# GpSimd makes the third context chunk's low parts and the second batch's query parts ahead of the near columns' comparisons

## What was changed

GpSimd's `pool_split(pool, 3)` goes ahead of `pool_near(pool, 0)`, and in its place stands a wait for the eight normalized tiles of x. For the second batch `pool_query_hi` goes ahead of `pool_near`. In `lead`, four of the last chunk's eight comparisons stand ahead of the last query product instead of behind it.

```diff
--- before.py
+++ after.py
@@ -196,7 +196,7 @@
     lead = ([K0, K1, TURN[0], V0, QUERY[0]] + NEARK + [K10, K11, ("mask", 0)]
             + mixed([V10, V11, NEARQ[0], K20, NEARQ[1], V20, NEARQ[2], K21, NEARQ[3]], maxima(1))
             + mixed([V21, K30, V30, K31, V31, TURN[1], TURN[2], QUERY[1]], maxima(2))
-            + mixed([QUERY[2], TURN[3], TURN[4], QUERY[3]], maxima(0)) + mixed([QUERY[4]], maxima(3)))
+            + mixed([QUERY[2], TURN[3], TURN[4], QUERY[3]], maxima(0)) + maxima(3)[0:4] + QUERY[4:5] + maxima(3)[4:8])
     SHIFT = [(0, 0, "S", i) for i in range(2)]
     ahead = [use for use in lead if len(use) == 2]
 
@@ -696,8 +696,9 @@
         pool_mask(pool, 0)
         pool_query_hi(pool, 0)
         pool_split(pool, 2)
+        pool_split(pool, 3)
         pool_near(pool, 0)
-        pool_split(pool, 3)
+        pool.wait_ge(xn_ready, NT)
         pool_query_lo(pool, 0)
         pool.wait_ge(ql_ready, 1)
         for i in range(2):
@@ -705,8 +706,8 @@
             pool.wait_ge(k2_set, i + 3)
         pool_split(pool, 4)
         pool_mask(pool, 1)
+        pool_query_hi(pool, 1)
         pool_near(pool, 1)
-        pool_query_hi(pool, 1)
         pool.wait_ge(pro_full, len(ahead))
         pool.memset(V[1][:, :, :, DK:DK + 1], 1.0).then_inc(ones_set, 1)
         for g in range(FIRST, NKT * B):
```

## The computation

```python
def _L0_xattn_ref(src, dst, mask, Wq, Wk, Wv, Wo, rel_bias):   # src = context, dst = layernorm(x)
    q = (dst @ Wq.T).reshape(B, T_q, H, D_K)                    # H = 16, D_K = 16
    k = (src @ Wk.T).reshape(B, T_k, H, D_K)
    v = (src @ Wv.T).reshape(B, T_k, H, D_K)
    scores = jnp.einsum('bqhd,bkhd->bhqk', q, k)
    bias = rel_bias[:, rp_bucket]                               # differs only in the near columns
    scores = jnp.where(mask, scores + bias[None], -1000000000.0)
    attn = jax.nn.softmax(scores, axis=-1)
    out = jnp.einsum('bhqk,bkhd->bqhd', attn, v).reshape(B, T_q, H * D_K)
    return out @ Wo.T
x = x + _L0_xattn_ref(ctx_1024, _layernorm(x, axis=-1), mask, ...)
x = x + _L0_attn_ref(_layernorm(x, axis=-1), ...)
x = x + _L0_ffn_ref(_layernorm(x, axis=-1), ...)
```

## Baseline

| | |
|---|---|
| time, median of 3 runs | 1330.42 us (1326.41 to 1333.34) |
| profiled execution, time | 1327.74 us |
| profiled execution, span | 1326.0 us |
| mean granted TensorE clock | 0.992 |
| TensorE matmul busy | 1280.7 us (97%) |
| VectorE busy | 969.7 us (73%) |
| ScalarE busy | 823.0 us (62%) |
| GpSimd busy | 639.5 us (48%) |

### Its profile

One profiled execution on the slowest core, in us unless ns is written; L12 is line 12 of the kernel. 1 busy time (PEld: TensorE's weight loads), 2 busy tenths in 40 slices (PEclk: granted clock), 3 DMA queues, 4 the chain that ended last, 5 costly groups with the idle time before them and its releaser, 6 DMA issues.

```text
span 1326.0 us, 35964 instructions
## 1 busy us (share of the span) xinstructions
PE 1280.7 (97%) x14430; PEld 1107.6 (84%) x14430; DVE 969.7 (73%) x2499; ACT 823.0 (62%) x1549; POOL 639.5 (48%) x507
## 2 busy tenths in 40 slices
PE   9699999999999999999999999979999999999997
PEld 8488988988988898898898887768788888888885
DVE  7766677677676667757767754779888888888888
ACT  6267767767767767777777676756544444444443
POOL 4553333442443434333344213643376777777764
PEclk9899999999999999999999999999999999999999
DMA  5243233223223323323322235100101101110000
GB/s 171 60 120 79 68 79 86 75 65 85 77 71 92 76 72 85 79 68 80 86 73 66 68 76 168 67 1 1 64 1 64 65 22 43 65 64 1 1 1 32
DMA packets 72101, 86.73 MB, mean 65 GB/s; under 512 B 19600, under 2 KB 59264, under 8 KB 70656
## 3 DMA queue, kind: packets, MB, share of 16 engines
q1 hardware_dynamic: 71568, 84.31, 23.4%
q10 hardware_dynamic: 368, 0.14, 0.0%
HBM read 55.04 MB, written 3.15 MB: 44 GB/s over the span
## 4 chain that ended last, share of the span: by engine, by line
PE 79%; DVE 9%; issue 5%; POOL 4%; ACT 3%; POOLq 0%; ACTq 0%; DVEq 0%
PE ps L1865 12%; PE ps L1832 11%; PE ps L372 11%; PE ps L381 8%; PE ps L438 8%; PE ps L387 7%; PE ps L423 7%; PE ps L424 6%; DVE kHL L503 3%; POOL f_acc L1691 1%; ACT kHL L463 1%; PE ps L394 1%; DVE ps L512 1%; PE ps L1844 1%; PE ps L404 1%
## 5 line engine op out<-in xcount | busy, mean ns | idle before, releaser
L491 ACT ACTIVATE pT<-ps,mcols 128x512 f32<-128x512 f32 (+1 forms) x416 | 309.1, 775 | 96.6 <-PE ps L424 55.9
L557 POOL TENSOR_TENSOR cL<-ctx,cH 128x1024 fp32r<-128x1024 f32 (+2 forms) x63 | 120.6, 1914 | 425.9 <-ACT cH L450 425.9
L503 DVE TENSOR_TENSOR kHL<-ps,kHL 64x512 fp32r<-64x512 f32 (+2 forms) x256 | 146.7, 573 | 176.2 <-ACT kHL L463 171.6
L512 DVE CUSTOM_DVE_ANT_0 ps<-ps,mneg 128x512 f32<-128x512 f32 (+1 forms) x384 | 231.7, 650 | 34.9 <-PE ps L387 32.4
L423 PE MATMUL ps<-qh,kHL 128*128 128x256 f32 (+1 forms) x832 | 220.1, 287 | 0.1
L424 PE MATMUL ps<-q,k 128*128 128x256 f32 (+1 forms) x832 | 215.4, 282 | 0.0
L387 PE MATMUL ps<-kHL,qh 128*128 128x512 f32 (+2 forms) x512 | 176.0, 375 | 9.2 <-issue 3.7
L1737 ACT ACTIVATE f_part<-ps,f_gate 128x256 f32<-128x256 f32 x256 | 107.4, 471 | 110.9 <-PE ps L1865 99.1
L1757 DVE SCALAR_TENSOR_TENSOR f_vh<-ps,f_gate,f_vh 128x128 f32<-128x128 f32 x448 | 157.3, 351 | 20.5
L1691 POOL TENSOR_TENSOR f_acc<-f_acc,f_part 128x512 f32<-128x512 f32 x128 | 165.5, 1293 | 13.8 <-ACT f_part L1737 13.7
L463 ACT ACTIVATE kHL<-ps 64x512 fp32r<-64x512 f32 (+2 forms) x256 | 127.5, 498 | 57.4 <-PE ps L372 52.9
(11 more groups left out here) (214 smaller groups left out, 2852.9 us busy)
## 6 DMA issues: line engine op xcount, KB each, us to landing
k<-kHL SPq DMA_DIRECT2D x192, 128.0 KB, 2.4
ctx<-in_ctxT SPq DMA_DIRECT2D x32, 512.0 KB, 4.5
vraw<-in_vw SPq DMA_DIRECT2D x8, 1024.0 KB, 5.2
oraw<-in_ow SPq DMA_DIRECT2D x8, 1024.0 KB, 7.8
ctx<-in_ctxT SPq DMA_DIRECT2D x16, 321.0 KB, 3.4
ctx<-in_ctxT SPq DMA_DIRECT2D x16, 256.0 KB, 3.7
m<-in_mask SPq DMA_DIRECT2D x16, 200.1 KB, 4.4
qkw<-in_qkT SPq DMA_DIRECT2D x1, 2048.0 KB, 7.7
```

What stands on the lines that cost most here:

```text
L491: act.activation(pT[0:kw, g % PTR, c], psS[0:kw, u % 3, :], ACT.Exp, bias=s["mcols"][0:kw, 1, t, b:b + 1], scale=s["mcols"][0:kw, 0, t, b: ...
L503: v.tensor_tensor(kHL[par][other, 2 * i + g, k0:k0 + w], bank(n)[rows, 0:w], kHL[par][rows, 2 * i + g, k0:k0 + w].bitcast(F32), ALU.subtra ...
L512: v.tensor_tensor_reduce(bank(n)[:, 0:w], bank(n)[:, 0:w], bias, 1.0, -3e38, ALU.add, ALU.max, mx[:, par, i, c:c + 1]).then_inc(maxed, 1)
```

## Measured

New time over old: 0.9933, so faster.

| | before | after |
|---|---|---|
| time, median | 1330.42 us (1325.46 to 1333.34, 5 runs) | 1320.51 us (1319.78 to 1321.09, 5 runs) |
| profiled execution, time / span | 1327.74 / 1326.0 us | 1320.51 / 1318.7 us |
| mean granted TensorE clock | 0.992 | 0.995 |

The ratio is 0.9933, with a 95% interval of 0.9907 to 0.9959: 0.67% faster. The medians differ by 9.9 us and the spans of the two profiles by 7.3. Two things about the title: the chunk whose split moved is chunk 3, the last of four, and the change also has the wait for the normalized tiles, which the title leaves out.

What follows compares the result with a forecast made beforehand. In the first 75 us the engines wait on each other; after that TensorE is the limit (97% busy). The terms 3.1 + 0.8 + 0.5 = 4.4 us gave 1326.0 us, 8 in 10 within 1321.5 to 1330.0.

Steps and rivals of the forecast that it cites:

- costs nothing: Opening: GpSimd's wait for the normalized rows, ending near 45.7 us, puts it some 7 us later for a while, at no cost.
- The earlier split: Opening, chunk 3: split ahead of the near bias moves VectorE's key subtraction from 41.42 to about 38.3, 3.1 us earlier.
- The two reorderings: Opening's end: second batch's query parts ahead of its near bias, 0.8 us; four comparisons ahead of last query product, 0.5.
- The rival of the prediction: Second batch's query parts or chunk 4's low part 6 us behind TensorE's need: about 1332 us; no separate chance given.
- After the opening: Behind the first 75 us: TensorE is the limit, so the opening's 4.4 us survive to the end, no more and no less.

## Review

### Why the gain was about twice what was predicted

**What the result was.** The change took the kernel from 1330.42 to 1320.51 us (ratio 0.9933, interval 0.9907 to 0.9959). The prediction said 1326.0, with a range from 1321.5 to 1330.0, and gave 0.79 to a change within 0.5%. The direction was right; the time lies 1 us below the range, and the change is over 0.5%. Of the 5.5 us between 1326.0 and 1320.51, 2.5 are the draw of the runs before: over 20 more runs the kernel before had a median of 1327.91 and not 1330.42. The rest is a gain of 7.4 us where the prediction added up 4.4.

**The main cause.** Two things moved, and they carry all of it: GpSimd's split of chunk 3 ahead of the near bias, and the wait that makes GpSimd stand still until VectorE has normalized the eight tiles of x. With these two alone the kernel took 1320.34 us. With the wait alone it took 1323.41, 4.5 us under the kernel before (1327.91 over 20 runs). With the whole change but without the wait it took 1325.63, only 2.3 under it. VectorE's seven normalizing instructions, and the small one ahead of them, do not run beside a GpSimd instruction: before, the seven took 4.50 us, each of the first two ending with GpSimd's instruction beside it; with GpSimd waiting, 2.35. It is the wait that ended a collision.

**The step that failed.** The prediction looked at the wait only as a delay of GpSimd and said that it "costs nothing"; it let the normalized rows end near 45.7 us, as late after the key subtraction as before. They ended at 43.42, which is 43.04 on the time axis of the trace before, as everything up to the first near bias came 0.38 us later in the trace after. The term that it counted as zero was worth 2.5 us in the trace (2.15 on the seven tiles, 0.38 on the operation with 128x7 elements), and brought the clock with it. The sign was in the trace before: the first tiles took 1.28 and 1.69 us and the last 0.40 for the same shape, and the first two ended just behind GpSimd's instructions, at 45.39 and 47.01. A group's total of 4.50 us for seven hides that. The row that the prediction was read from showed the first of the seven alone, at 1.28 us.

**The clock.** The prediction left TensorE's clock out. Before, TensorE idled 3.03 us ahead of 49.48 and then had a granted clock of 0.50 (1.2 GHz) from 52 to 54.9, so the first query product behind the normalization took 2.90 us; after, it idled 0.89 and the product took 1.53. With that idle time filled with products of zeros in the kernel before, and nothing else changed, the product took 1.53 too, it ended 1.4 us earlier, and the time was 1326.46 against 1327.59. The seven traces go the same way: behind 3.03, 5.82 and 6.24 us of idle time the product took 2.90, 2.58 and 2.17 us, behind 0.89 to 1.55 it took 1.53. Another stretch at 0.50, at 72.6 to 75.3, stands in the trace of the kernel before alone, at 1.0 us; what brought it there stays open. The Trainium skill (TensorE: Matmul & The Clock Gate, What's actually happening) has two states of the clock, 1.2 and 2.4 GHz, set by how busy TensorE has been; the trace agrees, with 0.50 and 1.00 and the product of 2.90 us at 1.53.

**The earlier split came as predicted.** With chunk 3 split ahead of the near bias, the key subtraction was to start 3.1 us earlier, bounded by the root and the key copy of ScalarE and not by TensorE's 5.40 us of idle time. It started 3.2 us earlier, counted from the first near bias (8.14 us behind it before, 4.94 after).

**The two reorderings were over-rated.** The second batch's query parts ahead of its near bias were to give 0.8 us and the four comparisons ahead of the last query product 0.5. TensorE's wait of 0.76 us did go, and the comparison that had waited starts 1.17 us earlier than without the two reorderings. But ScalarE works without a pause from 61.32 on, and in its order a split of 1.04 us stands ahead of the key copy that VectorE and then TensorE need, so the following comparison starts only 0.36 us earlier. 0.37 us are left at the third near bias, in all three kernels with the reorderings, and nothing in the medians: 1320.51 us with them and 1320.34 without. Alone in the kernel before they gave 1329.23 us against 1327.91, no gain, because without the wait they put more of GpSimd's instructions beside the normalization (6.53 us for the seven tiles).

**The sum by the traces.** Of the 8.6 us up to the third near bias, the earlier split gave 3.2, the end of the collision 2.5, the clock at the first query product 1.4, the stretch at 72.6 that only the trace before has 1.0 and the reorderings 0.4. The prediction had the first of these, nothing for the second, third and fourth, and 1.3 for the last.

**The rival of the prediction** (GpSimd, held back, comes too late for the second batch) did not come about: GpSimd was done with those parts by 55.21 and the near bias could start at 55.91, when the comparisons that it waits for were done.

**After the opening** the prediction let the gain survive to the end, no more and no less. It held, 8.3 us between the two traces, until the end of the cross-attention, 7.6 were left late in the expert layer and 7.3 at the end. Why 1 us was lost stays open.

### What to carry to other kernels

Where two engines exclude each other, a wait that looks like pure delay can make the kernel faster: hold the engine with slack while the one on the critical path does its few exclusive instructions. Look for such collisions by the single durations of equal instructions, not by a group's total, and compare their ends with the ends of the other engine's instructions. Before work is moved into another engine's slack, check what it will stand beside there. Where a change shortens an idle time of TensorE behind which the clock had fallen, add what the products behind it took too long.

### What the runs showed of the hardware

VectorE's subtract-and-multiply with per-partition scalars (128x256, f32, source and target in SBUF) does not run while a GpSimd instruction runs. Alone it takes about 0.34 us apiece (2.35 for seven); beside a stream of GpSimd instructions they alternate, one of each, and each ends just behind the GpSimd instruction beside it: they take 1.28 and 1.42 us beside splits of 1.31 and 1.26, 1.69 beside a mask of 1.53, 1.31 beside a memset of 1.37, and 0.70 beside query parts of 0.65. The memset has no source tensor and collides too, and so does an instruction of 128x7 elements with two constants (0.55 and 0.84 us instead of 0.17). A product of two tensors of 128x7 elements beside the same memsets took 0.17 in both kernels. The statistics of the same tiles do not collide either, as the kernel before shows:

```profile
33.28 4.04 POOL L572 TENSOR_TENSOR near<-dN,mneg 128x2048 bf16<-128x2048 bf16 x1 [10.11 <-ACT dN L339]
...
33.99 2.38 DVE L731 BATCH_NORM_STATS2 stats<-x 128x6 f32<-128x256 f32 x7
```

Seven of them took 2.38 us, 0.34 apiece, wholly within GpSimd's near bias. The Trainium skill (SBUF — State Buffer, Who interferes with whom) says that a VectorE instruction in a 2-port mode, which `tensor_scalar` can enter, contends with GpSimd for one shared pair of ports; whichever issues first has it for the whole instruction, and "the other **fully blocks**". The traces agree, by the ends of the tiles in the kernel before and in the changed kernel without its wait. That the cause is this pair of ports, and not something else that the two share, no run here shows by itself; an instruction of another kind for the same normalization was not tried.

The times of the kernel before spread over 8 us (1325.4 to 1333.3, 42 runs), those with the split and the wait over 2 us (1319.4 to 1321.1, 9 runs). With TensorE's idle time filled with products of zeros, 12 runs spread over 2.8 us, where 17 of the kernel before beside them spread over 7.1. Of the 37 runs of the kernel before in the experiments, all above 1329.5 us had a mean granted clock of 0.991 or less, all below 1327 us one of 0.992 or more. So stretches at the lower clock, in the opening or elsewhere, are a likely cause of the spread; only one run of each kernel was traced, so it is not shown.
